# Order of the work at the head of cross attention, and its weights loaded during the scan before it

### What does this kernel compute?

```python
# stage 1: selective scan, 256 channels, 64 states
def step(h, inputs):
    d_t, B_t, C_t, u_t = inputs
    dA = jnp.exp(d_t[:, :, None] * A)
    h = h * dA + (d_t * u_t)[:, :, None] * B_t[:, None, :]
    y_t = jnp.einsum('bdn,bn->bd', h, C_t)
    return (h, y_t)
_, ys = jax.lax.scan(step, h0, seq)
y = (jnp.transpose(ys, (1, 0, 2)) + u * D) * jax.nn.silu(z)
return residual + y @ W_out

# stage 2: cross attention, 16 heads of 64; TEXT = 77, IMG = 16, MAXREL = 16
q = _heads(x @ Wq)
k = _heads(ctx_t @ Wk)
v = _heads(ctx_t @ Wv)
sim = jnp.einsum('bihd,bjhd->bhij', q, k) * SCALE
dist = jnp.clip(jnp.arange(TEXT)[None, :] - jnp.arange(nq)[:, None], -MAXREL, MAXREL) + MAXREL
sim = sim + jnp.einsum('bihd,ijd->bhij', q, rel_k[dist]) * SCALE
attn = jax.nn.softmax(sim, axis=-1)
out = jnp.einsum('bhij,bjhd->bihd', attn, v)
out = out + jnp.einsum('bhij,ijd->bihd', attn, rel_v[dist])
...
out = out + stream(Wk_ip, Wv_ip, ctx_i) * (jnp.tanh(alpha) + 1.0)
out = out + stream(Wk_ap, Wv_ap, ctx_a) * (jnp.tanh(beta) + 1.0)
return out.reshape(b, nq, INNER) @ Wo + bo
```

### Which lines change?

The weights of cross attention get a buffer that is allocated before both stages. During the scan two of the four work buffers of the first stage lie in it; these two are free once the scan steps begin, and in the scan's second quarter SyncE issues one weight block after every eighth row fetch, seven in all. SyncE's fetches are written out in place of a hardware loop. The first quarter of the scan adds up every state one step after it was turned, without the put-off order.

At the head of cross attention the loads begin with the context. TensorE then does the far transposes, batch 0's context, the transposes of x with the far keys before the last four, batch 0's keys and values with one far value step after each, then the near queries, now in two pairs of PSUM banks by turns, and batch 0's queries last. GpSimd's addition of the output bias to x (L858) waits for the transposed x, and VectorE's small preparations (L1005 to L1011) move behind the keys and values.

```diff
-        work = [sb(f"work{i}", [P, B * PADDED]) for i in range(4)]
+        spare = c_weights[:].rearrange("p a n -> p (a n)")
+        work = [spare[:, 0:B * PADDED], sb("work1", [P, B * PADDED]), sb("work2", [P, B * PADDED]),
+                spare[:, B * PADDED:2 * B * PADDED]]
         b_rows = sb("b_rows", [P, B_DEEP, QUARTER])
...
-                steps(nc.sync, fetch, quarter, B_DEEP, B_DEEP)
+                for j in range(NS):
+                    fetch(quarter, j, quarter * NS + j, j % B_DEEP)
+                    if quarter == 1 and j % 8 == 4 and j // 8 < 7:
+                        i = j // 8
+                        if i == 0:
+                            sp.wait_ge(scan_setup, 1)
+                        sp.dma_start(c_weights[:, i, :], io["c_weights"][:, i, :]).then_inc(c_loaded, 16)
+            sp.wait_ge(c_loaded, 7 * 16)
...
+                if quarter == 0:
+                    for j in range(8):
+                        turn_state(j, j % HC_DEEP, first=(j == 1))
+                        if j > 0:
+                            add_up(j - 1, (j - 1) % HC_DEEP, start=(j == 1))
+                    with nc.tensor.Fori(8, NS - HC_DEEP + 1, HC_DEEP) as j:
+                        for i in range(HC_DEEP):
+                            pe_step(quarter, j + i, j + (n0 + i), i)
+                    continue
...
-        weights = sb("weights", [P, 7, INNER])
+        weights = c_weights
...
+        near_bank = [pj, [banks[:, 2, :], banks[:, 3, :]]]
...
-        FAR_AT = {0: 0, 2: 1, 4: 2, 6: 3}
+        FIRST_STEPS = (0, 3, 4, 5, 6, 1, 2)
...
-            sp.dma_start(w_q, io["c_weights"][:, 0, :]).then_inc(loaded, 16)
+            sp.dma_start(far_in, io["c_ctx"][:, 0::2, :]).then_inc(far_loaded, 16)
+            sp.dma_start(ident[:], io["ident"]).then_inc(far_loaded, 16)
+            sp.dma_start(ctx_in[:], io["c_ctx"][:, 0:2, :]).then_inc(ctx_loaded, 16)
             for dst, src in LOADS:
                 sp.dma_start(dst[:], io[src]).then_inc(loaded, 16)
-            sp.dma_start(far_in, io["c_ctx"][:, 0::2, :]).then_inc(far_loaded, 16)
-            sp.dma_start(weights[:, 1:7, :], io["c_weights"][:, 1:7, :]).then_inc(kv_loaded, 16)
 
             def load(b, slot, last=False):
                 for c in range(2):
                     after(sp, pj_done[c], (b - 1) * UNITS + 1)
-                sp.dma_start(ctx_in[:], io["c_ctx"][:, bass.ds(2 * b, 2), :]).then_inc(ctx_loaded, 16)
+                if not (isinstance(b, int) and b == 0):
+                    sp.dma_start(ctx_in[:], io["c_ctx"][:, bass.ds(2 * b, 2), :]).then_inc(ctx_loaded, 16)
                 if isinstance(b, int) and b == 0:
...
-            pool.wait_ge(norm.xn_ready, 4)
-            pool.wait_ge(loaded, 16 * (len(LOADS) + 1))
+            pool.wait_ge(xnt_ready, 4)
+            pool.wait_ge(loaded, 16 * len(LOADS))
...
-            act.wait_ge(loaded, 16 * (len(LOADS) + 1))
-            nc.scalar.activation(factor[:], factor[:], ACT.Tanh).then_inc(act_setup, 1)
...
-            for pair in range(PAIRS):
-                if pair in FAR_AT:
-                    keep_far(FAR_AT[pair])
-                act.wait_ge(near_q, 2 * pair + 1)
-                nc.scalar.activation(
-                    near[:, :, :].rearrange("p i (b a) -> p b a i", a=PAIRS)[:, 0:B // 2, pair, :],
-                    pj[0][:, 0:4 * NEAR].rearrange("p (b i) -> p b i", b=4), ACT.Copy, scale=DH ** -0.5)\
-                    .then_inc(near_copied[0], 1)
-            keep_far(4)
-
-            def copy_projected(b, slot, step):
-
-                act.wait_ge(pj_done[0], b * UNITS + (step + 1))
+            def copy_projected(b, slot, step, place=None):
+
+                act.wait_ge(pj_done[0], b * UNITS + ((step if place is None else place) + 1))
...
+                    act.wait_ge(rel_k0_ready, 1)
...
-            for step in range(UNITS):
-                copy_projected(0, 0, step)
+            for place, step in enumerate(FIRST_STEPS[0:5]):
+                copy_projected(0, 0, step, place)
+                keep_far(place)
+            act.wait_ge(loaded, 16 * len(LOADS))
+            nc.scalar.activation(factor[:], factor[:], ACT.Tanh).then_inc(act_setup, 1)
+            for pair in range(PAIRS):
+                act.wait_ge(near_q, 2 * pair + 1)
+                nc.scalar.activation(
+                    near[:, :, :].rearrange("p i (b a) -> p b a i", a=PAIRS)[:, 0:B // 2, pair, :],
+                    near_bank[pair % 2][0][:, 0:4 * NEAR].rearrange("p (b i) -> p b i", b=4), ACT.Copy, scale=DH ** -0.5)\
+                    .then_inc(near_copied[0], 1)
+            for place in (5, 6):
+                copy_projected(0, 0, FIRST_STEPS[place], place)
...
-            nc.vector.memset(one_half[:], 0.0).then_inc(half_marked, 1)
-            dve.wait_ge(half_marked, 1)
-            for a in range(2):
-                nc.vector.memset(one_half[a * DH:(a + 1) * DH, a:a + 1], 1.0).then_inc(half_marked, 1)
-            nc.vector.tensor_scalar(rel_k[:], rel_k[:], rel_k0[:], None, ALU.subtract).then_inc(rel_k_ready, 1)
-            dve.wait_ge(act_setup, 1)
-            nc.vector.tensor_scalar(factor[:], factor[:], 1.0, None, ALU.add).then_inc(act_setup, 1)
-            for q in range(4):
-                dve.wait_ge(tr_x, q + 1)
-                nc.vector.tensor_copy(
-                    xn_t[:, q * BANK:(q + 1) * BANK].rearrange("p (b r h) -> p b h r", b=2, h=2),
-                    banks[:, 4 + q, :].rearrange("p (b h r) -> p b h r", b=2, h=2)).then_inc(xnt_ready, 1)
-            for pair in range(PAIRS):
-                dve.wait_ge(near_q, 2 * pair + 2)
-                nc.vector.tensor_scalar(
-                    near[:, :, :].rearrange("p i (b a) -> p b a i", a=PAIRS)[:, B // 2:B, pair, :],
-                    pj[1][:, 0:4 * NEAR].rearrange("p (b i) -> p b i", b=4), DH ** -0.5, None, ALU.mult)\
-                    .then_inc(near_copied[1], 1)
-            def copy_projected(b, slot, step):
-
-                dve.wait_ge(pj_done[1], b * UNITS + (step + 1))
+            def copy_projected(b, slot, step, place=None):
+
+                dve.wait_ge(pj_done[1], b * UNITS + ((step if place is None else place) + 1))
...
+            copy_projected(0, 0, 0, 0)
+            for q in range(4):
+                dve.wait_ge(tr_x, q + 1)
+                nc.vector.tensor_copy(
+                    xn_t[:, q * BANK:(q + 1) * BANK].rearrange("p (b r h) -> p b h r", b=2, h=2),
+                    banks[:, 4 + q, :].rearrange("p (b h r) -> p b h r", b=2, h=2)).then_inc(xnt_ready, 1)
             dve.wait_ge(far_kept, 1)
-            for step in range(UNITS):
-                copy_projected(0, 0, step)
+            for place in range(1, 5):
+                copy_projected(0, 0, FIRST_STEPS[place], place)
+            nc.vector.memset(one_half[:], 0.0).then_inc(half_marked, 1)
+            dve.wait_ge(half_marked, 1)
+            for a in range(2):
+                nc.vector.memset(one_half[a * DH:(a + 1) * DH, a:a + 1], 1.0).then_inc(half_marked, 1)
+            nc.vector.tensor_scalar(rel_k[:], rel_k[:], rel_k0[:], None, ALU.subtract).then_inc(rel_k_ready, 1)
+            dve.wait_ge(act_setup, 1)
+            nc.vector.tensor_scalar(factor[:], factor[:], 1.0, None, ALU.add).then_inc(act_setup, 1)
+            for pair in range(PAIRS):
+                dve.wait_ge(near_q, 2 * pair + 2)
+                nc.vector.tensor_scalar(
+                    near[:, :, :].rearrange("p i (b a) -> p b a i", a=PAIRS)[:, B // 2:B, pair, :],
+                    near_bank[pair % 2][1][:, 0:4 * NEAR].rearrange("p (b i) -> p b i", b=4), DH ** -0.5, None, ALU.mult)\
+                    .then_inc(near_copied[1], 1)
+            for place in (5, 6):
+                copy_projected(0, 0, FIRST_STEPS[place], place)
...
-            pe.wait_ge(loaded, 16 * (len(LOADS) + 1))
-            pe.wait_ge(far_loaded, 16)
+            pe.wait_ge(far_loaded, 32)
             for b in range(B):
                 ins = nc.tensor.transpose(far_bank[:, b * P:(b + 1) * P], far_in[:, b, :], ident[:])
             ins.then_inc(far_turned, 1)
-            for t in range(TILES):
-                if t % 4 == 0:
-                    pe.wait_ge(norm.xn_ready, t // 4 + 1)
-                ins = nc.tensor.transpose(banks[:, 4 + t // 4, (t % 4) * P:(t % 4 + 1) * P], xn[:, t, :], ident[:])
-                if t % 4 == 3:
-                    ins.then_inc(tr_x, 1)
-
-            pe.wait_ge(xnt_ready, 4)
             xb = xn_t[:].rearrange("p (b t) -> p b t", t=L)
             def project_far(step):
 
                 after(pe, far_kept, step)
                 if step == 0:
                     pe.wait_ge(far_copied, 1)
-                    pe.wait_ge(kv_loaded, 16)
                     for pair in range(PAIRS):
                         ins = nc.tensor.matmul(far_bank[:, pair * P:(pair + 1) * P], w_k[:, 1, pair * P:(pair + 1) * P],
                                                far_ip, start=True, stop=True)
...
```

(82 more changed lines are left out.)

### What does the profiler show before the change?

How to read it: one execution, slowest core, us unless ns; L and a number is a source line. 1 busy time by engine, 2 the same in 40 slices (tenths; PEclk the granted TensorE clock), 3 DMA queues, 4 the chain that set the end, 5 groups by cost and what they waited for, 6 DMA issues and landing times. The chain is left out here.

```text
span 1866.7 us, 33871 instructions
## 1 busy us (share of the span) xinstructions
PE 1641.9 (88%) x9006; PEld 1201.1 (64%) x9008; DVE 1324.5 (71%) x2250; ACT 1295.7 (69%) x4094; POOL 1088.2 (58%) x1227
## 2 busy tenths in 40 slices
PE   5599999999999999699999999999779948997824
PEld 2456656666665666468888888878459946886612
DVE  6889989998999999636666666672523345775477
ACT  4689989998999999447777777772312236996223
POOL 1189978997998899406555556572254534332024
PEclk9589999999999999899999999999789977998956
DMA  1133323332333233310000000010235532332000
GB/s 43 40 94 104 105 91 98 105 107 82 104 107 101 90 106 104 119 49 4 9 9 9 9 5 3 6 40 1 98 116 167 192 111 74 97 91 62 1 19 23
DMA packets 75773, 130.47 MB, mean 70 GB/s; under 512 B 11027, under 2 KB 33691, under 8 KB 75275
## 3 DMA queue, kind: packets, MB, share of 16 engines
q1 hardware_dynamic: 70056, 106.81, 19.3%
q0 software_dynamic: 5600, 22.30, 3.5%
HBM read 117.69 MB, written 14.29 MB: 71 GB/s over the span
## 5 line engine op out<-in xcount | busy, mean ns | idle before, releaser
L292 POOL TENSOR_TENSOR m_work<-m_du,m_b_rows 128x1024 f32<-128x1024 f32 x256 | 600.2, 2364 | 137.8 <-DVE m_work L516 72.4
L516 DVE TENSOR_TENSOR_SCAN m_work<-m_banks,m_work 128x1024 f32<-128x1024 f32 x256 | 578.9, 2284 | 19.3 <-ACT m_banks L378 8.3
L378 ACT ACTIVATE m_banks<-m_delta,m_a_neg 128x510 f32<-128x510 f32 x512 | 361.8, 801 | 1.2 <-DVE m_work L516 1.2
L620 PEld LDWEIGHTS m_banks<-m_ident,m_work 128*128 128x128 f32 x2048 | 225.2, 143 | 145.4 <-DVE m_work L516 98.2
L620 PE MATMUL m_banks<-m_ident,m_work 128*128 128x128 f32 x2048 | 279.1, 280 | 22.9 <-DVE m_work L516 17.0
L971 ACT ACTIVATE c_e_b<-c_banks,c_nmax 128x77 f32<-128x77 f32 (+2 forms) x768 | 242.9, 341 | 72.8 <-DVE c_nmax L1074 71.9
L629 PE MATMUL m_banks<-m_hc,m_ident 128*128 128x512 f32 x512 | 263.5, 596 | 0.4
L883 POOL TENSOR_TENSOR c_e_b<-c_e_b,c_z_inv 128x154 f32<-128x154 f32 (+2 forms) x384 | 169.6, 471 | 160.5 <-DVE c_z_inv L1083 158.6
L394 ACT ACTIVATE m_hc<-m_banks,m_c_cols 128x256 f32<-128x256 f32 x512 | 242.5, 587 | 0.0
L389 ACT ACTIVATE m_hc<-m_banks,m_c_cols 128x256 f32<-128x256 f32 x388 | 194.5, 575 | 26.0 <-PE m_banks L620 26.0
L631 PE MATMUL m_banks<-m_hc,m_ident 128*128 128x512 f32 (+1 forms) x512 | 209.6, 491 | 0.0
(11 more groups left out here) (397 smaller groups left out, 2793.2 us busy)
## 6 DMA issues: line engine op xcount, KB each, us to landing
m_b_rows<-m_b_scratch SPq DMA_DIRECT2D x256, 256.0 KB, 3.2
h_v_stack<-h_piece_scratch SPq DMA_DIRECT2D x48, 96.0 KB
h_k_stack<-h_piece_scratch SPq DMA_DIRECT2D x144, 32.0 KB
c_weights<-in_c_weights SPq DMA_DIRECT2D x1, 3072.0 KB, 11.6
h_piece_scratch<-h_pieces SPq DMA_DIRECT2D x8, 384.0 KB, 3.0
e_x_sorted<-in_e_fill SPq DMA_DIRECT2D x1, 2838.0 KB
e_rows<-e_x_sorted SPq DMA_DIRECT2D x22, 129.0 KB, 3.2
e_y_back<-e_y_pairs SPq DMA_DIRECT2D x8, 256.0 KB, 4.9
```

Source lines behind the costliest of these rows:

```text
L292: nc.gpsimd.tensor_tensor(bx[slot % 2].rearrange("p (k n) -> p k n", k=CT), du[:, :, cols], over_k(b_rows[:, slot, :]), ALU.mult).then_inc ...
L378: ins = nc.scalar.activation(time(decay[slot % 2])[:, 2 * k:2 * k + 2, 1:], time(delta[:, k, cols])[:, :, 1:], ACT.Exp, scale=a_neg[:, k, ...
L516: nc.vector.tensor_tensor_scan(state[slot], decay[slot], bx[slot], 0.0, ALU.mult, ALU.add)\
L620: ins = nc.tensor.transpose(turned_block(i)[:, k * P:(k + 1) * P], state[slot % 2][:, k * QUARTER + i * P:k * QUARTER + (i + 1) * P], iden ...
```

### How long did it take before?

| | |
|---|---|
| time, median of 3 runs (lowest to highest) | 1869.16 us (1867.33 to 1870.48) |
| the profiled execution: time / span | 1868.52 us / 1866.7 us |
| mean granted TensorE clock | 0.936 |
| busy: PE (TensorE) | 1641.9 us, 88% |
| busy: DVE (VectorE) | 1324.5 us, 71% |
| busy: ACT (ScalarE) | 1295.7 us, 69% |
| busy: POOL (GpSimd) | 1088.2 us, 58% |
| scan steps start (L495 done), last one ends | 84.7 us, about 764 us |
| cross attention's first instruction, its near loop | 775.3 us, 829.29 us |

### What was expected?

TensorE was taken to set the pace, on the path to the near loop and in the scan; 9.3 us from the head plus 2 from the scan made 11.3, from 1869.2 to about 1858 us, range 1853 to 1864 eight times in ten.

### Did it help?

Faster: a run takes 0.79% less time than it did.

The changed kernel takes 1855.88 us (median of 5 runs, 1851.79 to 1859.41), the kernel before, timed again beside it, 1870.48 us (5 runs, 1867.33 to 1872.84). The ratio is 0.9921 with a 95% interval of 0.9902 to 0.9940: 0.79% faster, which is 14.8 us (the two medians are 14.6 us apart). The profiled executions stand at 1851.8 us and 1866.7 us of span, 14.9 us apart. The experiments further down were timed beside the kernel before in two other series, where its median was 1868.00 us (first three) and 1869.12 us (last three), so kernels are compared by their ratios to it and not by their times.

A forecast was written before the change was run, and what follows sets the result against it.

The forecast's parts named there:

- both terms of the sum: Head of cross attention 9.3 us less, plus scan about 2 us less: 11.3 us.
- one statement beside the sum: Weight load moved from the head into the scan: its earlier place in itself saves nothing.
- near pairs: Head: eight near pairs at 1.24 us, no longer alternating with far steps on single buffers, make 10 us, to 815.
- That TensorE stood waiting behind VectorE's subtraction: Head: first projection waits 3.62 us because the subtraction took 4.24 us beside GpSimd's bias addition; the change fills that wait.
- That the same addition would cost about 1 us in its new place: Head: the bias addition, now at about 790, may hold up VectorE's key copy, adding 1 us.
- That the load's earlier place in itself saves nothing: Head: weights are in place when the first projection starts, so the order costs, not the load; no saving.
- The prediction's own timetable: Head: far keys done by 790, first batch's keys from 790, values and far steps to 805, near loop at 820.
- The head's term: Head of cross attention: near loop starts at 820 in place of 829.3, 9.3 us less.
- keys, values and far steps: Head: four far steps of 1.7 us and four projections of 1.7 to 1.8 make 14, plus 1, to 805.
- the tail: End of the head: one exposed copy (1.3 us) and two query projections (3.7 us), putting the near loop at 820.
- The scan's term: Scan: adding up in regular order fills some of TensorE's gaps before 100 us, about 2 us less.
- The counter-case: Scan: seven 512 KB pieces each stall it some 3 us, 21 us in all, about 1879 us; slower given 0.03.

The follow-up runs named there:

- first three: Changed kernel with old head and early weights: 0.9981; with new head and late weights: 0.9966; with the put-off order back in the scan's first quarter: 0.9943.
- last three: Kernel before with only the subtraction moved: 0.9992; changed kernel with near queries through one pair of banks: 0.9942; changed kernel with bias addition later: 0.9892.

### Why was the prediction right, and where its terms were off?

The forecast was 1858 us within 1853 to 1864, 11.3 us faster; measured were 1855.88 us, 14.8 us faster. Direction and range held, and the main mechanism was right; both terms of the sum were too small, and one statement beside the sum was wrong. In what follows the head is the time from the first load of cross attention to its loop over near positions, the far rows are the image and audio rows of the context's first half, and the near pairs are the queries of the near positions for eight pairs of attention heads.

**The main cause is the new order at the head of cross attention, on weights that are already there.** The head fell from 54.02 to 41.94 us, 12.1 of the 14.9 us by which the profiled spans differ. (The scan gave 4.2 us; a start 0.9 us earlier and 2.5 us more in the rest of attention are spread between executions.) With the old order put back and the weights still early, the head took 54.18 us and the kernel 1864.18 us. With the new order and the weights loaded at the head, it took 51.45 us and the kernel 1859.88 us. As ratios to the kernel before, these two stand at 0.9981 and 0.9966, the whole change at 0.9921. So the order alone takes 2.6 us off the head, the early load alone nothing, and the two together 12.1.

**That TensorE stood waiting behind VectorE's subtraction: right.** The subtraction took 4.24 us while GpSimd added a bias, 0.31 us once it did not stand beside it. Moving it alone, in the kernel before, took 2.7 us off the head. The page "SBUF — State Buffer" of the Trainium skill, section "SBUF: two separate sides", says that VectorE, in a two-port mode or with two inputs from SBUF (the on-chip memory outside PSUM), and GpSimd share one pair of ports as an exclusive lock, held for a whole instruction. The traces agree with a lock, though they do not show VectorE's mode: 4.24 against 0.31 us for the subtraction and 3.01 against 0.22 us for the key copy, and each ended 0.1 us behind the addition. Copies out of PSUM were not held: 0.80 us beside the addition and 0.79 without it.

**That the same addition would cost about 1 us in its new place: right.** It held VectorE's copy of the far rows' keys, and TensorE waited 1.16 us. With the addition moved behind the first near query the head took 40.65 us, 1.3 less. So the change left that much unclaimed.

**That the load's earlier place in itself saves nothing: right for the old order, wrong as a statement about the change.** The prediction read "the weights are in place" from a start of the far keys at 17.0 us into the head. In the kernel with only the subtraction moved, the weights came at 16.0 us: they landed 1 us before the visible wait ended. The new order wants them at 9.4 us, and with one late transfer it lost 9.5 of its 12.1 us. The prediction's own timetable had the far keys done by 790, 14.7 us into the head, which the old load could not have served. The sum was spared only because it was made for a kernel that has the early load anyway; that the time came out says nothing for this statement. A late load by single blocks, the far keys' block first, was not tried.

**The head's term, 9.3 us, was too small: 12.1.** The mis-sized part is the stretch from the first transposes of the head to batch 0's keys. The prediction gave it 10 us, "between about 780 and 790", and so put the keys 14.7 us into the head (790 against 775.27); it took 7.3, and they came at 11.9 (782.04 against 770.19). For 1.5 of these 2.9 us the far keys account: the prediction took them at 3.68 us, a row in which TensorE ran near half speed (granted clock 0.54) after a wait of 3.62 us. In the new order TensorE comes to them straight from transposes and they took 2.21 us, the clock rising meanwhile (0.88 from 779.5 to 782). For the rest of the 10 us the prediction had no row. The rest held: keys, values and far steps 15.7 us (forecast 15), near pairs 10.2 (10), the tail 4.2 (5). The double banks are worth 3.9 us of the head, measured by taking them away.

**The scan's term, 2 us, was too small: 4.2 over the whole scan in this pair of traces.** The direction was right. In the first 21 us of steps, filling the gaps gave PE 1.84 us more busy time (15.72 against 13.88), about what the prediction had counted. What it left out is the clock: over those 21 us it was granted at 0.76 in place of 0.57, and TensorE reached full speed 11 us after the first product and not 18. With the old order back alone in that quarter (the adding up of the first eight states put off) the quarter took 172.30 us in place of 168.18, with 13.88 us busy at 0.59 in its first 21 us, so the order gives the first quarter's gain; how it divides between filled gaps and clock no run separates. The whole scan is less sharp. In that kernel it took 2.0 us more and not 4.1, because later quarters came out shorter; over the eight kernels it took 674.9 to 675.7 us in the five without that order and 677.7 to 679.9 in the three with it. The page "TensorE: Matmul & The Clock Gate" of the Trainium skill, section "Part 1: The HAM clock gate", says that the array's clock is gated to 1.2 GHz while it is idle or cold and let through at 2.4 GHz once it is busy; the traces agree: eight transposes 1.94 us before, 1.04 us behind the rise.

**The counter-case, that the weight pieces stall the scan by some 21 us: did not happen.** The second quarter took 169.89 us with seven pieces of 512 KB in it and 169.75 without, at a DMA share of 0.41 in place of 0.33. The difference is inside the spread of that quarter: 168.15 to 169.89 us in the five kernels with the pieces, 168.33 to 169.76 in the three without.

What stays open: 2.5 us more in the rest of attention in the profiled execution (473.03 against 470.53, with 471.0 to 472.7 in the six other kernels); and quarters of the scan that take 168.1 or 169.8 us without a pattern that I found. The kernel with the late bias addition was measured at 0.9892 against 0.9921, but the intervals overlap and only 1.3 us are traced; whether the rest is real was not settled.

### What carries over to other kernels?

When one wait is taken away, look for what lands just behind it: here weights that came 1 us before the visible wait ended became, loaded at the head in one transfer, a 7.88 us wait in the new order. Move the load and the order together, and test them apart. Take the price of a TensorE stretch from a row at the clock it will have after the change: rows that follow a wait may stand at half speed, and filling a gap may give back the clock as well as the gap (here 0.76 in place of 0.57). Before a long GpSimd instruction is moved, check which VectorE instructions without a PSUM operand it will then stand beside.

### What did the runs show of the hardware that was not expected?

- A short wait can cost more than itself, and its length does not say when. At the same place of the new head TensorE waited 1.16 us in one kernel, 1.68 us in another and 1.70 us in a third. Behind the first two the clock stayed at 1.00; behind the third it was 0.83 over 10 us, a far step took 3.04 us in place of 1.88, and the head took 43.49 us in place of the 41.94 us of the first. In the old head with only the subtraction moved, a wait of 1.98 us was followed by matmuls at 1.00. What decides it was not found.
- GpSimd's addition of 4.5 us stretched VectorE's short instructions that read and write on-chip memory outside PSUM until it was over (0.31 to 4.24 us, 0.22 to 3.01 us), and left alone those with a PSUM source (0.80 us beside it, 0.79 without) and memsets (0.06 us for 128x2 beside it and without it).
- Seven transfers of 512 KB between the scan's row transfers raised the DMA share from 0.33 to 0.41 and did not lengthen the quarter beyond its spread (169.89 against 169.75 us).
